# Projecting k into four column tiles, ahead of q, in a transformer block on one core

## What was changed

The weights and the result of k go from 64 rows by 512 tokens to two halves (cosine and sine) of 128 partitions by 128 tokens, with one of four token tiles on each block of 32 partitions. k moves to slot 11, q to 13, qrot to 15. GpSimd does split_k ahead of split_q. The shift of the sine half by DMA goes; k's parts are stored one by one, ahead of q's. In the head, only batch 0's statistics come first, ScalarE issues the loads of x for batches 1 to 15, and the first waits for weights move behind the start of batch 0.

```diff
-FIRST, REST = slice(0, 2 * TT), slice(2 * TT, NB * TT)
-BETWEEN, SOME = ("xnT", "q", "qrot", "k"), 4
+FIRST, REST = slice(0, TT), slice(TT, NB * TT)
+BETWEEN, SOME = ("xnT", "k", "q", "qrot"), 4
...
-         6: ("gate", 0, 1), 8: ("up", 0, 1), 9: ("mT", 0, 3), 10: ("xnT", 2, 0), 11: ("q", 2, 0),
-         12: ("gate", 0, 2), 13: ("qrot", 2, 0), 14: ("up", 0, 2), 15: ("k", 2, 0),
+         6: ("gate", 0, 1), 8: ("up", 0, 1), 9: ("mT", 0, 3), 10: ("xnT", 2, 0), 11: ("k", 2, 0),
+         12: ("gate", 0, 2), 13: ("q", 2, 0), 14: ("up", 0, 2), 15: ("qrot", 2, 0),
...
@@ sync
-            for b in range(NB):
-                sp.dma_start(x_all[:, TT * b:TT * b + TT, :],
-                             x[b].rearrange("p (t c) -> p t c", t=TT)).then_inc(s_x[b], 16)
-                if b == 1:
-                    for dst, src in ((ident, eye), (wq, wqT), (wqr, wqrT), (rq, rope_q), (bqs, bq2),
-                                     (wkk, wkkT), (bks, bk2), (rk, rope_k), (wv, wvT), (bv, bv_rows)):
-                        sp.dma_start(dst[:], src).then_inc(s_w, 16)
...
+            load_x(sp, 0)
+            sp.dma_start(ident[:], eye).then_inc(s_eye, 16)
+            for dst, src in ((wkk, wkkT), (bks, bk2), (rk, rope_k), (wq, wqT), (wqr, wqrT), (bqs, bq2),
+                             (rq, rope_q), (wv, wvT), (bv, bv_rows)):
+                sp.dma_start(dst[:], src).then_inc(s_w, 16)
...
+            def store_k(b, j):
+                held(sp, s_kp, 3 * b + j + 1)
+                sp.dma_start(bass.AP(tensor=k_scr.tensor, offset=j * 32 * S,
+                                     ap=[[P, TT], [S, 32], [1, P]]),
+                             kp[:, j, :]).then_inc(s_kw, 16)
...
-                    store_q(i + 2, 0)
-                    held(sp, taken["k"], i + 3)
-                    gate(sp, s_kadd, i + 2)
-                    sp.dma_start(ksin[:, :], kk[32:64, :]).then_inc(s_kk, 16)
-                    store_q(i + 2, 1)
-                    store_q(i + 2, 2)
+                    for half in range(2):
+                        gate(sp, s_k[half], 3 * 16 * (i + 2))
+                    for j in range(3):
+                        store_k(i + 2, j)
+                    for j in range(3):
+                        store_q(i + 2, j)
                     load_q(i + 2, par, 0)
-                    load_q(i + 2, par, 1)
+                    if "S" not in st:
+                        load_q(i + 2, par, 1)
+                    held(sp, s_kw, 3 * 16 * (i + 3))
+                    load_k(i + 2, par, 0)
+                    if "S" in st:
+                        load_q(i + 2, par, 1)
                 if "C" in st:
                     gather_sums(sp, i, 0)
-                if "A" in st:
-                    held(sp, s_kp, 3 * (i + 3))
-                    for half in range(2):
-                        gate(sp, s_k[half], 3 * 16 * (i + 2))
-                    sp.dma_start(k_scr.rearrange("b r t -> r b t"), kp[:, :, :]).then_inc(s_kw, 16)
                 if "B" in st:
                     load_max(i + 1, 1 - par, 0)
                 if "A" in st:
-                    held(sp, s_kw, 16 * (i + 3))
-                    load_k(i + 2, par, 0)
                     load_q(i + 2, par, 2)
...
@@ tensor
-            pe.wait_ge(s_w, 16 * 10)
+            pe.wait_ge(s_eye, 16)
...
                 if kind == "k":
-                    return nc.tensor.matmul(bank(kind, b)[0:64, :], wkk[:, :], xnT[:, :], start=True, stop=True)
+                    pe.wait_ge(taken["xnT"], b + 1)
+                    if isinstance(b, int) and b == 0:
+                        pe.wait_ge(s_w, 16 * 9)
+                    for a in range(2):
+                        for t in range(TT):
+                            last = nc.tensor.matmul(bank(kind, b)[32 * t:32 * t + 32, a * P:a * P + P],
+                                                    wkk[:, a, :], xnT[:, t * P:t * P + P],
+                                                    start=True, stop=True, tile_position=(0, 32 * t))
+                    return last
...
@@ scalar
             act.wait_ge(s_set, 1)
+            nc.scalar.activation(warm[:, :], eps[:, :], ACT.Sqrt, bias=eps[:, 0:1])
+            for b in range(1, 8):
+                load_x(act, b)
...
             deviation(0, FIRST)
+            for b in range(8, 12):
+                load_x(act, b)
 
             def prepare():
+                for b in range(12, NB):
+                    load_x(act, b)
                 deviation(1, REST)
...
@@ vector
             invert_deviation(0, FIRST)
-            dve.wait_ge(s_w, 16 * 10)
-            dve.wait_ge(s_ones, 6)
...
-                    nc.vector.scalar_tensor_tensor(kk[:, :], bank(kind, b)[0:64, :], bks[:, 0:1], rk[:, :],
-                                                   ALU.add, ALU.mult).then_inc(taken[kind], 1)
+                    for a in range(2):
+                        last = nc.vector.scalar_tensor_tensor(kk[:, a, :], bank(kind, b)[:, a * P:a * P + P],
+                                                              bks[:, a:a + 1], rk[:, a, :],
+                                                              ALU.add, ALU.mult)
+                    last.then_inc(taken[kind], 1)
...
+                    if "S" in st and n == 3:
+                        dve.wait_ge(s_w, 16 * 9)
+                        dve.wait_ge(s_ones, 6)
...
@@ gpsimd
             def split_k(b):
-                held(pool, s_kk, 16 * (b + 1))
-                nc.gpsimd.tensor_tensor(kres[:, :], kk[0:32, :], ksin[:, :], ALU.add).then_inc(s_kadd, 1)
+                held(pool, taken["k"], b + 1)
+                nc.gpsimd.tensor_tensor(kres[:, :], kk[:, 0, :], kk[:, 1, :], ALU.add).then_inc(s_kadd, 1)
...
                 if "A" in st:
+                    split_k(i + 2)
                     split_q(i + 2)
                 if "B" in st:
                     split_max(i + 1, 0)
                 if "F" in st:
                     rounding_h(i, 0, par)
                     hidden(i, 3, par)
-                if "A" in st:
-                    split_k(i + 2)
                 if "C" in st:
                     mask_context(i, 0)
```

More of the change, by code:

```diff
@@ L131, in block_kernel @@
         eps = sb("eps", [P, 1])
+        warm = sb("warm", [P, 1])
         ident = sb("ident", [P, P])
@@ L134, in block_kernel @@
         wqr = sb("wqr", [P, D])
-        wkk = sb("wkk", [P, 64])
+        wkk = sb("wkk", [P, 2, 32])
         wv = sb("wv", [P, 32])
@@ L138, in block_kernel @@
         bqs = sb("bqs", [P, 2])
-        bks = sb("bks", [64, 1])
+        bks = sb("bks", [P, 2])
         bv = sb("bv", [P, TT, 32])
@@ L142, in block_kernel @@
         rq = sb("rq", [P, 2, S])
-        rk = sb("rk", [64, S])
+        rk = sb("rk", [P, 2, P])
         WC = 6 * P + FF
@@ L154, in block_kernel @@
         qp = sb("qp", [P, 3, S], BF16)
[L155 to L158, removed]
+        kk = sb("kk", [P, 2, P])
+        kres = sb("kres", [P, P])
+        kp = sb("kp", [P, 3, P], BF16)
         vstage = sb("vstage", [P, TT, 32])
@@ L207, in block_kernel @@
         s_x = [sem(f"x_loaded{b}") for b in range(NB)]
+        s_eye = sem("identity_loaded")
         s_w = sem("weights_loaded")
@@ L234, in block_kernel @@
         s_kp = sem("k_parts_ready")
-        s_kk = sem("k_shifted")
         s_mr1 = sem("m_split_step")
@@ L337, in repeated, with load_x @@
             return bass.AP(tensor=scr.tensor, offset=offset, ap=lead + [[1, width]])
+        def load_x(eng, b):
+            eng.dma_start(x_all[:, TT * b:TT * b + TT, :],
+                          x[b].rearrange("p (t c) -> p t c", t=TT)).then_inc(s_x[b], 16)
         def gather_sums(sp, b, gp):
@@ L351, in _ @@
             counted[sp] = s_held_sp
-            for b in range(NB):
-                sp.dma_start(x_all[:, TT * b:TT * b + TT, :],
-                             x[b].rearrange("p (t c) -> p t c", t=TT)).then_inc(s_x[b], 16)
-                if b == 1:
-                    for dst, src in ((ident, eye), (wq, wqT), (wqr, wqrT), (rq, rope_q), (bqs, bq2),
-                                     (wkk, wkkT), (bks, bk2), (rk, rope_k), (wv, wvT), (bv, bv_rows)):
-                        sp.dma_start(dst[:], src).then_inc(s_w, 16)
-                    sp.dma_start(wf[:], w_ffn).then_inc(s_wf, 16)
-                    for dst, src in ((wo, woT), (bo, bo_rows), (rows, ctx_rows)):
-                        sp.dma_start(dst[:], src).then_inc(s_wlate, 16)
+            load_x(sp, 0)
[3 more added lines that the diff above has]
+                sp.dma_start(dst[:], src).then_inc(s_w, 16)
+            sp.dma_start(wf[:], w_ffn).then_inc(s_wf, 16)
+            for dst, src in ((wo, woT), (bo, bo_rows), (rows, ctx_rows)):
+                sp.dma_start(dst[:], src).then_inc(s_wlate, 16)
             held(sp, s_ones, 6)
@@ L471, in unit @@
                 if kind == "q":
-                    pe.wait_ge(taken["xnT"], b + 1)
                     return nc.tensor.matmul(misc[:, :], wq[:, :], xnT[:, :], start=True, stop=True)
@@ L585, in body @@
```

(20 more changed lines are left out.)

## The computation

```
xn = layernorm(x)
q = rope(xn @ Wq.T + bq);  k = rope(xn @ Wk.T + bk);  v = xn @ Wv.T + bv
scores = einsum('bthd,bshd->btsh', q, k) * scale      # k, v repeated over 4 heads
attn = einsum(softmax(scores over s), v) @ Wo.T + bo
h = silu(fp4(xn) @ fp4(w_gate).T) * (fp4(xn) @ fp4(w_up).T)
out = x + attn + fp4(h) @ fp4(w_down).T
```

## Where the time went without the edit

| what | value |
| --- | --- |
| median of 3 executions | 1121.18 us (1114.3 to 1123.5) |
| span of the profiled execution | 1110.8 us |
| TensorE matmul busy | 1025.9 us (92%) |
| VectorE busy | 873.1 us (79%) |
| ScalarE busy | 704.5 us (63%) |
| GpSimd busy | 680.6 us (61%) |
| mean granted TensorE clock | 0.955 |

### One profiled run, no edit

One profiled execution on the slowest core, in us unless ns is written; L12 is line 12 of the kernel. 1 busy time (PEld: TensorE's weight loads), 2 busy tenths in 40 slices (PEclk: granted clock), 3 DMA queues, 4 the chain that ended last, 5 costly groups with the idle time before them and its releaser, 6 DMA issues.

```text
span 1110.8 us, 22029 instructions
## 1 busy us (share of the span) xinstructions
PE 1025.9 (92%) x5161; PEld 364.9 (33%) x5161; DVE 873.1 (79%) x1193; ACT 704.5 (63%) x1384; POOL 680.6 (61%) x928
## 2 busy tenths in 40 slices
PE   2389999999999989999899999999899999999996
PEld 1023333333333333333233333333233333333332
DVE  6697998887979869797688978798697978988530
ACT  0006676766767656676666757676576767677693
POOL 5453758576575827757385775848467585846272
PEclk8568999999999989999899999999899999999998
DMA  6110111111011110101111010111101111110000
GB/s 228 57 43 34 43 46 38 50 30 64 19 56 41 43 47 26 58 28 51 44 32 63 24 58 30 46 51 37 52 21 52 39 47 52 39 48 12 12 13 31
DMA packets 33100, 50.12 MB, mean 45 GB/s; under 512 B 10624, under 2 KB 19072, under 8 KB 32960
## 3 DMA queue, kind: packets, MB, share of 16 engines
q1 hardware_dynamic: 32960, 48.61, 13.3%
HBM read 33.66 MB, written 12.58 MB: 42 GB/s over the span
## 4 chain that ended last, share of the span: by engine, by line
PE 57%; POOL 14%; DVE 12%; issue 11%; DMA 2%; POOLq 2%; ACT 2%; SPq 1%; DVEq 1%; ACTq 0%
PE cps L553 15%; PE scT L541 14%; PE sc L528 13%; DVE negm L751 6%; PE misc L518 4%; PE misc L493 4%; POOL qs L902 3%; DVE gt L778 2%; PE misc L501 2%; POOL qp L897 2%; POOL qs L914 2%; POOL xn L931 2%; POOL xn L933 2%; POOLq L303 1%; PE misc L507 1%
## 5 line engine op out<-in xcount | busy, mean ns | idle before, releaser
L751 DVE TENSOR_REDUCE negm<-sc 128x2 f32<-128x1024 f32 x512 | 607.1, 1211 | 125.7 <-PE sc L528 123.5
L654 ACT ACTIVATE probs<-scT 128x512 f32<-128x512 f32 x960 | 521.1, 594 | 241.1 <-PE scT L541 219.8
L528 PE MATMUL sc<-K,Q 72*128 72x512 bf16 x1024 | 357.6, 393 | 33.4 <-DMA K<-k_scr 24.3
L541 PE MATMUL scT<-Q,K 75*128 75x512 bf16 x960 | 370.1, 388 | 14.5 <-issue 12.2
L553 PE MATMUL cps<-probs,V 128*32 128x512 f32 x2048 | 276.4, 612 | 0.5 <-ACT probs L654 0.5
L541 PEld LDWEIGHTS scT<-Q,K 75*128 75x128 bf16 x960 | 94.5, 98 | 269.2 <-ACT probs L654 180.9
L528 PEld LDWEIGHTS sc<-K,Q 72*128 72x128 bf16 x1024 | 99.1, 99 | 153.1 <-DVE negm L751 52.2
L927 POOL TENSOR_TENSOR xn<-xn,xst 128x512 f32<-128x512 f32 x16 | 16.9, 1058 | 125.9 <-DVE xst L825 125.9
L931 POOL TENSOR_TENSOR hh<-hh,hmag 128x704 f32<-128x704 f32 x32 | 54.1, 1692 | 55.6 <-DVE hmag L710 55.4
L553 PEld LDWEIGHTS cps<-probs,V 128*32 128x32 f32 x2048 | 40.5, 108 | 107.0 <-ACT probs L654 93.5
L942 POOL TENSOR_TENSOR hh<-gt,up 128x352 f32<-128x352 f32 x64 | 59.5, 929 | 25.8 <-ACT up L635 23.8
(11 more groups left out here) (113 smaller groups left out, 1123.1 us busy)
## 6 DMA issues: line engine op xcount, KB each, us to landing
Q<-q_scr SPq DMA_DIRECT2D x64, 288.0 KB
q_scr<-qp SPq DMA_DIRECT2D x48, 128.0 KB
K<-k_scr SPq DMA_DIRECT2D x96, 48.0 KB
x_all<-x SPq DMA_DIRECT2D x16, 256.0 KB, 5.2
rep<-d_scr SPq DMA_DIRECT2D x16, 256.0 KB, 3.3
out<-ob SPq DMA_DIRECT2D x16, 256.0 KB, 2.1
k_scr<-kp SPq DMA_DIRECT2D x16, 96.0 KB, 1.8
ksin<-kk SPq DMA_DIRECT2D x16, 64.0 KB, 2.9
```

The lines of the kernel that those rows point to most:

```text
L528: nc.tensor.matmul(sc[:, q % NS, :], Q[0:KC, par, h, t * P:t * P + P], K[0:KC, par, h // GH, :], start=True, stop=True).then_inc(s_sc, 1)
L541: nc.tensor.matmul(transposed(b, e), K[0:KM, par, g, c * P:c * P + P], Q[0:KM, par, GH * g + j, :], start=True, stop=True).then_inc(s_scT, 1)
L654: nc.scalar.activation(probs[:, e % NP, :], transposed(b, e), ACT.Exp, scale=SCALE).then_inc(s_exp, 1)
L751: nc.vector.tensor_reduce(negm[:, g, col:col + 2], sc[:, q % NS:q % NS + 2, :], AX.X, ALU.max, negate=True).then_inc(s_max, 1)
```

## Timing with the edit

The kernel now needs 8.1% more time.

The changed kernel takes 1211.89 us (1202.45 to 1214.81), the kernel before 1119.21 us, measured again beside it. The ratio is 1.0807, with a 95% interval of 1.0749 to 1.0865: slower by 8%, some 93 us, about three times the forecast rise and outside the range.

What follows compares the result with a forecast made beforehand. The prediction took TensorE to bound the batch loop: 1121 us, plus 42 for longer waits, minus 4 for k's product and 9 for the head, gives 1150 us; 8 in 10 between 1122 and 1166.

Steps and rivals of the forecast that it cites:

- What bounds the loop, and where split_k goes: Batch loop: TensorE 92% busy, waiting for the maxima's transpose; split_k ahead of split_q lengthens that wait from 1.1 to 4.1 us.
- nothing absorbs them: Rival in the loop: TensorE's other waits shrink by as much, about 1108 us; faster by over 1% had chance 0.12.
- split_k was put at 3.0 us: GpSimd run before the maxima's release: three multiplies at 0.30, three adds or subtracts at 0.42, five gaps of 0.18 us.
- What a longer wait costs: Maxima's transpose on TensorE: 3.0 us more wait in each of 14 iterations, 42 us in all.
- k's narrow product gives back 4 us: TensorE's k projection: narrower product may return a little over a quarter of a microsecond a batch, some 4 us.
- The head gains 9 us: Head, once: sine shift (4.75 us) and most of k's late store (7.04) leave; later qrot and added split_k return about 3.

## Review

### Why the prediction was wrong

The kernel became slower by 93 us (1119.21 to 1211.89 us, ratio 1.0807) because the change puts split_k, GpSimd's splitting of k into three bfloat16 parts, into the run of GpSimd work that TensorE waits for, and TensorE pays for each longer wait twice: with the wait itself, and with a halved clock behind it. The first half was forecast, the second was not.

- **What bounds the loop, and where split_k goes: right.** The prediction said that TensorE is the bound and waits each batch for the transposed maxima, behind an unbroken GpSimd run of hidden, split_q and split_max, and that split_k would lengthen it. In the changed kernel split_k stands in that run, and the wait goes from 1.13 to 4.06 us; the forecast was 1.1 to 4.1. Over the whole execution these waits grow by 43.3 us, from 14.3 to 57.6, and TensorE's idle time by 46 us: nothing absorbs them. That the size came out so closely is in part luck: split_k was put at 3.0 us and takes 3.64, but from the start of hidden to the last piece of the maxima the run grew by only 2.81 us (10.12 to 12.93), as what stands behind split_k took 0.8 us less in the iteration shown.
- **What a longer wait costs: wrong, and this is the step that failed.** The prediction counted the wait's growth alone, 3.0 x 14 = 42 us. But from the end of a 4 us wait the granted clock is 0.55 over the next 6 us, and TensorE does 22 matmuls there, where the kernel before does 39 behind its wait of 1.13 us. With three unused matmuls put into the wait, the clock stayed at 1.00 behind ten of twelve waits and the changed kernel took 1165.16 us instead of 1211.89: the clock is worth 47 us. And three unused additions on GpSimd, put into the kernel before at the same place with nothing else changed, gave 1204.27 us against 1117.48: the wait alone, with what follows it, makes 87 of the 93 us. The trace of the kernel before could have told this. The same view in which the prediction read the waits at the transpose has another line of the same size, for gaps at the loop's edge; behind these gaps of 3.67 to 4.83 us a pair of score products took 1.03 us, where another pair takes 0.60 (waits, then two lines of the timeline):

```profile
PE scT L541 <- issue: 12.2, 3, 4.8
```

```profile
401.86 1.03 PE L541 MATMUL scT<-Q,K 75*128 75x512 bf16 x2 [3.67 <-issue]
...
508.11 0.60 PE L528 MATMUL sc<-K,Q 72*128 72x512 bf16 x2
```

- **k's narrow product gives back 4 us: not seen in the time.** The prediction put the gain at a little over a quarter of a microsecond a batch, without a row for it. The product's own time fell by more: in the first iteration with exponentials it stands in the chain of waits for 0.48 us instead of 1.00. But with TensorE's, GpSimd's and SyncE's orders put back and all other new parts kept, the kernel took 1122.14 us against 1119.37, ratio 1.0034; no gain is left in the sum of them.
- **The head gains 9 us: wrong, though small.** It was put together from the shift of the sines and k's late store leaving the chain, less some 3 us for work added behind. The first score product does start earlier, at 37.95 instead of 41.80 us, but the first product for the exponentials starts at 88.42 instead of 86.71 us. From the first projection to the first score product the chain is 6.59 us shorter (23.26 instead of 29.85), where 11.8 us were to leave it; the load of K alone takes 6.00 us there instead of 3.12. And the first projection starts 2.74 us later, at 14.69 instead of 11.95 us, as it waits for the last weight, whose transfer takes 8.43 us instead of 2.34. Behind the first score product four normalizations on VectorE take 3.77 us instead of 1.02, which costs another 2.75 us, and by the next split_q, at 64.61 instead of 63.45 us, the lead is gone. Why the normalizations take longer is open. For the late weight the trace offers a cause that no run tested: ScalarE's queue issues 15 loads of x, 256 KB each, between 0.92 and 9.74 us, beside it.

The Trainium skill, in "TensorE: Matmul & The Clock Gate", section "What's actually happening", says that "the default state is throttled, and activity releases the throttle"; section "HAM oscillation — how this bites in real kernels" describes a kernel that goes cold at every wait of its loop and pays for the transition each time. The traces agree: the granted clock falls to half behind each of the twelve waits of about 4.05 us here, and stays at 1.00 behind ten of twelve with the wait filled.

For the head, "DMA: Bandwidth & Descriptors", section "Issuing engines are not separate DMA queues", of the Trainium skill says that transfers end up on the same 16 DMA engines whichever engine started them, so that a second issuing engine saves only issue time. The 8.43 us of the last weight's transfer agree with it.

What stays open: which part costs the 0.3% that is left with all orders put back was not tried (in that run the first product for the exponentials starts at 91.14 us instead of 86.71, so the head is a candidate), and neither was whether split_k ahead of hidden, where k's early product would allow it, makes the wait shorter than before.

### What to carry to other kernels

Where TensorE is the bound, price a longer wait as its length plus a stretch at half clock behind it, and look in the trace before the change for a gap of about the new length to see what followed it. Here the two were about equal, 43 and 47 us. Before moving work up on a helper engine, find what it releases last: a few small operations ahead of a release that TensorE waits for cost far more than the same ones behind it. Orders on several engines belong together; putting one back alone (split_k behind its old neighbours again, k's store still in front in SyncE's queue) cost another 52 us, 1263.8 instead of 1211.89.

### What the runs showed of the hardware

In the loop of the kernel before, twelve waits of 0.98 to 1.13 us leave the clock at 1.00. In the changed kernel, behind twelve waits of 4.05 us, it falls to 1.2 GHz for 3 to 14 us, and it does behind waits of 4.45 us in the kernel before with the unused additions. Waits in between are not safe: with only split_k put back in its old place, ten of twelve waits of 1.70 to 1.86 us had half the clock behind them. Where three unused matmuls filled the long wait and left 1.28 us of it, the clock stayed at 1.00 behind ten of twelve, and the kernel was 47 us faster for them. And 54 us less GpSimd busy time (680.6 to 626.9 us) went with a kernel 93 us slower: the place of the work counted, not its sum.

A store that waits in a queue holds up what stands behind it: with the order of SyncE's queue left as the change has it, and the orders of TensorE and GpSimd put back, SyncE waited 26.6 us for k's parts, the 12 KB load of the maxima behind them went out late and took 7.96 us, and TensorE waited 6.65 us at that iteration's edge, and up to 9.3 us at others.
